# Feed-forward stage: inverse deviations on GpSimd, and the turn back between the value products

## What was changed

GpSimd now computes the inverse deviations, in fourteen dependent operations (the seed in one operation in place of two, each Newton step in four in place of three). Moments of tile b+2 are taken ahead of the norm of tile b+1, so the deviations have a whole cycle; `st`, `mv` and `rs` become double. Turns go to PSUM banks 0 and 1, turns back to bank 2, the output product to bank 3, gate products to 4 and 5 in alternation, value products to 6 and 7. TensorE does the turn back of tile b+1 after the first value product of tile b, not after the third; VectorE adds to the residual after the gate products, not before.

```diff
     def tensor(self, pe):
         def norm(b):
-            pe.wait_ge(s["put"], o + b)
-            flip4(pe, ps[:, 0, :], lambda c: self.R[:, b, 128 * c:128 * c + 128], self.ident, s["turned"])
+            pe.wait_ge(s["normed"], o + b - 1)
+            flip4(pe, ps[:, b % 2, :], lambda c: self.R[:, b, 128 * c:128 * c + 128], self.ident, s["turned"])
         def back(b):
             pe.wait_ge(s["normed"], o + b + 1)
-            flip4(pe, ps[:, 0, :], lambda c: self.HN[:, b % 2, c, :], self.ident, s["flipped"])
+            pe.wait_ge(s["put"], o + b)
+            flip4(pe, ps[:, 2, :], lambda c: self.HN[:, b % 2, c, :], self.ident, s["flipped"])
         norm(0)
+        norm(1)
         back(0)
         self.weights(pe)
         for b in range(NB + 1):
-            if b + 1 < NB:
-                norm(b + 1)
             if b < NB:
                 pe.wait_ge(s["put"], o + b + 1)
                 for n, m in enumerate(self.M):
-                    pe.wait_ge(s["gate"], 3 * (o + b - 1) + n + 1)
-                    pe.e.matmul(ps[0:m, 2 + n, :], ...
+                    at = 3 * b + n
+                    pe.wait_ge(s["gate"], 3 * o + at - 1)
+                    pe.e.matmul(ps[0:m, 4 + at % 2, :], ...
+            if b + 2 < NB:
+                norm(b + 2)
             if b:
...
             if b < NB:
                 for n, m in enumerate(self.M):
-                    pe.wait_ge(s["hid"], 3 * (o + b - 1) + n + 1)
-                    pe.e.matmul(ps[0:m, 5 + n, :], ...
+                    if n == 1 and b + 1 < NB:
+                        back(b + 1)
+                    at = 3 * b + n
+                    pe.wait_ge(s["hid"], 3 * o + at - 1)
+                    pe.e.matmul(ps[0:m, 6 + at % 2, :], ...
-            if b + 1 < NB:
-                back(b + 1)

+    def gpsimd(self, g):
+        s, o = self.s, NB * self.layer
+        for b in range(NB):
+            k = b % 2
+            x, y, t = self.vt[:, :], self.rs[:, k, :], self.tmp[:, :]
+            g.wait_ge(s["stats"], o + b + 1)
+            g.wait_ge(s["normed"], o + b - 1)
+            g.settle()
+            g.step(g.e.tensor_scalar(x, self.mv[:, k, :, 1], 1e-5, None, ALU.add))
+            g.settle()
+            g.step(g.e.tensor_scalar(y.bitcast(I32), x.bitcast(I32), -0.5, 1597463007.0, ALU.mult, ALU.add))
+            for last in (False, False, True):
+                g.settle()
+                g.step(g.e.tensor_tensor(t, y, y, ALU.mult))
+                g.settle()
+                g.step(g.e.tensor_tensor(t, t, x, ALU.mult))
+                g.settle()
+                g.step(g.e.tensor_scalar(t, t, -0.5, 1.5, ALU.mult, ALU.add))
+                g.settle()
+                ins = g.e.tensor_tensor(y, y, t, ALU.mult)
+                if last:
+                    ins.then_inc(s["root"], 1)
+                else:
+                    g.step(ins)
+            g.wait_ge(s["root"], o + b + 1)

     def vector(self, v):
+        def stats(b):
+            k = b % 2
+            v.wait_ge(s["turned"], o + b + 1)
+            v.wait_ge(s["stats"], o + b - 1)
+            for c in range(NT):
+                v.step(v.e.bn_stats(self.st[:, k, c, :], ps[:, k, 128 * c:128 * c + 128]))
+            v.settle()
+            v.wait_ge(s["root"], o + b - 1)
+            for c in range(NT):
+                ins = v.e.bn_aggr(self.mv[:, k, c, :], self.st[:, k, c, :])
+            ins.then_inc(s["stats"], 1)
         def norm(b):
             k = b % 2
+            v.wait_ge(s["root"], o + b + 1)
+            v.wait_ge(s["flipped"], o + b - 1)
+            v.wait_ge(s["stats"], o + b + 1)
...
+        stats(0)
+        stats(1)
         norm(0)
         self.weights(v)
         for b in range(NB + 1):
+            if b + 2 < NB:
+                stats(b + 2)
             if b + 1 < NB:
                 norm(b + 1)
+            if b < NB:
+                (three gate products, at HH from bank 6 + at % 2)
             if b:
                 (residual of tile b - 1)
-            if b < NB:
-                (three gate products)
```

More of the change, by code:

```diff
@@ L701, in signals @@
     def signals(cls, k):
-        names = ("turned", "flipped", "upg", "upr", "done", "put", "gate", "normed", "hid", "radd")
+        names = ("turned", "flipped", "upg", "upr", "done", "put", "gate", "normed", "hid", "radd", "stats", "root")
         return {n: k.sem(f"ffn_{n}") for n in names}
@@ L715, in __init__ @@
         self.GG, self.HH = sb("f_gg", [128, 2, 3, T]), sb("f_hh", [128, 2, 3, T])
-        self.st, self.mv = sb("f_st", [128, NT, 6]), sb("f_mv", [128, NT, 2])
-        self.vt, self.rs, self.tmp = sb("f_vt", [128, NT]), sb("f_rs", [128, NT]), sb("f_tmp", [128, NT])
+        self.st, self.mv = sb("f_st", [128, 2, NT, 6]), sb("f_mv", [128, 2, NT, 2])
+        self.vt, self.rs, self.tmp = sb("f_vt", [128, NT]), sb("f_rs", [128, 2, NT]), sb("f_tmp", [128, NT])
     def sync(self, sp):
@@ L753, in tensor @@
                 for n, m in enumerate(self.M):
-                    pe.wait_ge(s["gate"], 3 * (o + b - 1) + n + 1)
-                    pe.e.matmul(ps[0:m, 2 + n, :], self.W1[:, 341 + 128 * n:341 + 128 * n + m], self.HT[:, b % 2, :],
+                    at = 3 * b + n
+                    pe.wait_ge(s["gate"], 3 * o + at - 1)
+                    pe.e.matmul(ps[0:m, 4 + at % 2, :], self.W1[:, 341 + 128 * n:341 + 128 * n + m], self.HT[:, b % 2, :],
                                 start=True, stop=True).then_inc(s["upg"], 1)
+            if b + 2 < NB:
+                norm(b + 2)
             if b:
@@ L760, in tensor @@
                     pe.wait_ge(s["hid"], 3 * (o + b - 1) + n + 1)
-                    ins = pe.e.matmul(ps[:, 1, :], self.W2[0:m, n, :], self.HH[0:m, (b - 1) % 2, n, :],
+                    ins = pe.e.matmul(ps[:, 3, :], self.W2[0:m, n, :], self.HH[0:m, (b - 1) % 2, n, :],
                                       start=(n == 0), stop=(n == 2))
@@ L765, in tensor @@
                 for n, m in enumerate(self.M):
-                    pe.wait_ge(s["hid"], 3 * (o + b - 1) + n + 1)
-                    pe.e.matmul(ps[0:m, 5 + n, :], self.W1[:, 128 * n:128 * n + m], self.HT[:, b % 2, :],
+                    if n == 1 and b + 1 < NB:
+                        back(b + 1)
+                    at = 3 * b + n
+                    pe.wait_ge(s["hid"], 3 * o + at - 1)
+                    pe.e.matmul(ps[0:m, 6 + at % 2, :], self.W1[:, 128 * n:128 * n + m], self.HT[:, b % 2, :],
                                 start=True, stop=True).then_inc(s["upr"], 1)
-            if b + 1 < NB:
-                back(b + 1)
     def scalar(self, a):
@@ L778, in put @@
             a.wait_ge(s["upr"], 3 * (o + b - 1))
-            a.e.activation(self.HT[:, b % 2, :], ps[:, 0, :], ACT.Identity, bias=self.lb[:, 0:1],
+            a.e.activation(self.HT[:, b % 2, :], ps[:, 2, :], ACT.Identity, bias=self.lb[:, 0:1],
                            scale=self.lg[:, 0:1]).then_inc(s["put"], 1)
@@ L786, in scalar @@
                 a.wait_ge(s["hid"], 3 * (o + b - 1))
-                a.e.activation(self.GG[0:m, b % 2, n, :], ps[0:m, 2 + n, :], ACT.Gelu,
+                a.e.activation(self.GG[0:m, b % 2, n, :], ps[0:m, 4 + (3 * b + n) % 2, :], ACT.Gelu,
                                bias=self.b1[0:m, 1, n:n + 1]).then_inc(s["gate"], 1)
@@ L795, in norm @@
         def norm(b):
             k = b % 2
-            v.wait_ge(s["turned"], o + b + 1)
+            v.wait_ge(s["root"], o + b + 1)
+            v.wait_ge(s["flipped"], o + b - 1)
+            v.wait_ge(s["stats"], o + b + 1)
             for c in range(NT):
[L799 to L810, removed]
+                ins = v.e.tensor_scalar(self.HN[:, k, c, :], ps[:, k, 128 * c:128 * c + 128], self.mv[:, k, c, 0:1],
+                                        self.rs[:, k, c:c + 1], ALU.subtract, ALU.mult)
@@ L815, in vector @@
         for b in range(NB + 1):
+            if b + 2 < NB:
+                stats(b + 2)
             if b + 1 < NB:
                 norm(b + 1)
+            if b < NB:
+                for n, m in enumerate(self.M):
+                    at = 3 * b + n
+                    v.wait_ge(s["upr"], 3 * o + at + 1)
+                    v.wait_ge(s["gate"], 3 * o + at + 1)
+                    v.wait_ge(s["done"], o + b - 1)
+                    v.e.scalar_tensor_tensor(self.HH[0:m, b % 2, n, :], ps[0:m, 6 + at % 2, :], self.b1[0:m, 0, n:n + 1],
+                                             self.GG[0:m, b % 2, n, :], ALU.add, ALU.mult).then_inc(s["hid"], 1)
             if b:
@@ L820, in vector @@
                 for r, at in HALVES:
-                    ins = v.e.scalar_tensor_tensor(self.R[r, b - 1, at:T + at], ps[r, 1, :], self.b2[r, 0:1],
+                    ins = v.e.scalar_tensor_tensor(self.R[r, b - 1, at:T + at], ps[r, 3, :], self.b2[r, 0:1],
                                                    self.R[r, b - 1, at:T + at], ALU.add, ALU.add)
                 ins.then_inc(s["radd"], 1)
-            if b < NB:
```

(3 more changed lines are left out.)

## The program it belongs to

```python
h = shift_token(x)
mu = h.mean(-1, keepdims=True)
var = h.var(-1, keepdims=True)
h = (h - mu) / jnp.sqrt(var + 1e-05) * lg + lb
h = h @ w1 + b1                     # 128 -> 2 * 341
a, g = jnp.split(h, 2, axis=-1)
h = a * jax.nn.gelu(g, approximate=False)
x = x + h @ w2 + b2                 # 341 -> 128
```

## Where the time went without the edit

| what | before |
|---|---|
| median of 3 runs | 3196.48 us |
| profiled execution: time, span | 3192.22 us, 3190.4 us |
| share of busy time | PE 88%, DVE 75%, ACT 56%, POOL 40% |
| TensorE in 795 to 905 us (feed-forward of layer 0): busy, granted clock | 100.44 of 110 us, 0.99 |
| VectorE there; ScalarE; GpSimd | 92.44; 33.26; 0.00 us |
| VectorE in one cycle: 4 moments, 4 aggregates, 4 norms | 0.89, 0.38, 1.37 us |
| VectorE, the 12 operations from the added epsilon to the inverse deviation | 843.53 to 845.91 us |
| layer 0: end of the attention's residual, first put | 785.24, 792.63 us |

### Its profile

The page is one execution under the profiler, slowest core; times in us unless marked ns, Lnnn a source line. Parts: engine busy times, 40 slices in busy tenths (PEclk is TensorE's granted clock), DMA queues, the critical chain, the costliest instruction groups (busy, mean ns, idle before and its releaser), DMA issues.

```text
span 3190.4 us, 55549 instructions
## 1 busy us (share of the span) xinstructions
PE 2816.7 (88%) x20718; PEld 1521.5 (48%) x20844; DVE 2405.2 (75%) x5151; ACT 1792.1 (56%) x4719; POOL 1271.7 (40%) x1196
## 2 busy tenths in 40 slices
PE   4868999997986999998894999996699999999998
PEld 3734666664432666665342566663133333333332
DVE  8547898974877889894685666653888888888883
ACT  3325776764323777675223666652166676776676
POOL 0018989882006989894001111111132323323222
PEclk8988999999998999999897999997699999999999
DMA  6620111111000111111001111101343433424320
GB/s 147 142 73 19 30 36 25 36 25 31 1 21 13 25 36 25 36 25 36 7 1 53 37 40 40 34 14 42 100 127 84 113 102 98 117 78 122 87 82 15
DMA packets 165820, 173.55 MB, mean 54 GB/s; under 512 B 22123, under 2 KB 153365, under 8 KB 161045
## 3 DMA queue, kind: packets, MB, share of 16 engines
q1 hardware_dynamic: 156958, 162.66, 19.4%
q10 hardware_dynamic: 8592, 7.31, 0.7%
HBM read 85.27 MB, written 55.31 MB: 44 GB/s over the span
## 4 chain that ended last, share of the span: by engine, by line
PE 74%; DVE 12%; ACT 6%; issue 3%; DMA 2%; POOL 1%; SPq 1%; POOLq 0%; ACTq 0%; DVEq 0%
PE ps L492 7%; PE ps L1471 7%; PE ps L104 7%; PE ps L1446 6%; PE ps L1461 6%; PE ps L526 4%; PE ps L512 4%; PE ps L544 3%; PE ps L504 3%; PE ps L755 3%; PE ps L483 3%; PE ps L761 3%; PE ps L767 3%; DVE h_mx L1651 2%; ACT l_pm L566 2%
## 5 line engine op out<-in xcount | busy, mean ns | idle before, releaser
L1651 DVE TENSOR_REDUCE h_mx<-ps 128x1 f32<-128x512 f32 x1024 | 646.1, 682 | 68.7 <-PE ps L1446 68.6
L1576 ACT ACTIVATE h_pt<-ps 128x512 f32<-128x512 f32 x1024 | 549.0, 601 | 219.7 <-PE ps L1461 218.2
L566 ACT ACTIVATE l_pm<-ps,l_nmx 128x128 f32<-128x128 f32 x1024 | 360.6, 379 | 206.2 <-DVE l_nmx L639 206.2
L1446 PE MATMUL ps<-h_ks,h_qs 96*128 96x512 bf16 x1024 | 397.4, 390 | 38.3 <-DMA h_ks<-in_ones 24.3
L1461 PE MATMUL ps<-h_qs,h_ks 96*128 96x512 bf16 x1024 | 386.8, 383 | 2.9 <-ACT h_pt L1576 2.6
L471 POOL TENSOR_TENSOR l_t<-l_t 128x1024 f32<-128x1024 f32 x128 | 302.5, 2363 | 58.9 <-DVE l_t L630 58.8
L492 PE MATMUL ps<-l_wq,R 128*128 128x512 f32 x512 | 262.1, 637 | 67.5 <-DVE l_t L630 43.2
L435 POOL TENSOR_TENSOR l_pm<-l_pm,l_rc 128x1024 f32<-128x1024 f32 x128 | 243.1, 1899 | 133.5 <-DVE l_rc L655 132.2
L1471 PE MATMUL ps<-h_pt,h_va 128*32 128x512 f32 x2048 | 272.4, 604 | 0.0
L464 POOL TENSOR_TENSOR l_t<-l_t,l_inv 128x1024 f32<-128x1024 f32 x128 | 243.7, 1904 | 0.0
L622 DVE TENSOR_TENSOR l_t<-ps,l_tc 128x512 f32<-128x512 f32 x256 | 171.6, 670 | 79.8 <-PE ps L492 79.0
(11 more groups left out here) (214 smaller groups left out, 5788.7 us busy)
## 6 DMA issues: line engine op xcount, KB each, us to landing
qk_scratch<-h_part SPq DMA_DIRECT2D x96, 384.0 KB, 3.5
h_qs<-qk_scratch SPq DMA_DIRECT2D x16, 1152.0 KB
h_ks<-qk_scratch SPq DMA_DIRECT2D x16, 1152.0 KB
c_w<-in_taps SPq DMA_DIRECT2D x16, 1024.0 KB, 7.6
l_vs<-l_vt SPq DMA_DIRECT2D x32, 512.0 KB, 5.7
l_vs<-l_vt SPq DMA_DIRECT2D x32, 384.0 KB, 3.7
a_xin<-in_x SPq DMA_DIRECT2D x16, 256.0 KB, 5.9
s_scratch<-m_s ACTq DMA_DIRECT2D x16, 256.0 KB, 6.1
```

Of the source, the lines that this page charges most:

```text
L566: ins = a.e.activation(self.PM[:, k, w8, :], ps[:, 4 + half, 128 * (w8 % 4):128 * (w8 % 4) + 128], ACT.Exp, bias=self.nmx[:, k, w8:w8 + 1] ...
L1446: pe.e.matmul(ps[:, at % 3, :], QS[0:KR, k, h, 128 * qt:128 * qt + 128], KS[0:KR, k, h, :], start=True, stop=True).then_inc(self.seen, 1)
L1576: a.e.activation(self.PT[:, key % 2, j, n, :], ps[:, 3 + at % 3, :], ACT.Exp, scale=1.0 / math.sqrt(8.0)).then_inc(self.exp, 1)
L1651: v.e.tensor_reduce(mx[:, b % 2, u:u + 1], ps[:, at % 3, :], AX, ALU.max, negate=True).then_inc(self.maxed, 1)
```

## On the chip

About level: a run takes 0.45% less time than it did.

The changed kernel takes 3178.47 us, the median of 6 runs (3176.57 to 3182.18), against 3193.52 us before (6 runs, 3185.9 to 3199.73). The ratio is 0.9955, 95% interval 0.994 to 0.9969: 15 us faster by the medians. The profiled execution took 3176.57 us, its span is 3174.8 us.

The account below looks back on a forecast made before the run. TensorE was taken to set the pace in both feed-forward stages. From 3196.5 us, 27 us came off for shorter cycles and 2 us were added for the layer starts: 3171.5 us, range 3165 to 3180.

Parts of the forecast that it names:

- The main cause: Feed-forward cycle: with the turn back after the first value product, two value products cover ScalarE's put (0.79 us); 9.69 to 8.8 us.
- the third gate product's wait: Gate products on TensorE: with two gate banks the third waits for the first Gelu, adding 0.15 us to the cycle.
- GpSimd's chain: Inverse deviations on GpSimd: fourteen dependent operations take at most 5.3 us, probably 4, hidden in a cycle of 8.8.
- The feared 0.75 us for each operation: Way to end slower (slower: 0.03): GpSimd, sharing time with VectorE, needs 10.5 us for its chain, which sets the cycle; 3221 us.
- VectorE keeps up: VectorE in each cycle: 6.2 us of work in 8.8; norm done some 0.6 us before TensorE wants it.
- the count of cycles: Feed-forward stages: the gain of 0.9 us per cycle counted for 15 cycles and 2 layers, 27 us.
- The start of the layer: First put of each layer: GpSimd's chain, not hidden, takes 4 to 5 us instead of 2.4; 1 us net per layer.

## Review

### Why the prediction was right in direction and too large

**The main cause, right.** Before, each of 32 tiles had TensorE idle through ScalarE's put (0.79 us) between turn back and gate products. With the turn back after the first value product, two value products (1.72 us) cover the put. The cycle fell from 9.69 to 8.76 us, forecast 8.8. The 0.15 us that the forecast added for the third gate product's wait came out too (2.73 us for 2.58). Two kernels show what the gain needs. With the turn back put last again, and all else kept, the cycle was 10.11 us and the kernel took 3216.68 us, 25 more than the kernel before in those runs (3191.69): the put stood in the cycle again with 0.87 us, and three products through two PSUM banks cost 0.47 us more than in the changed kernel. With the inverse deviations put back on VectorE, in one place, and the turn back kept between the products, it was 9.62 us and 3197.88 us. The place of the turn back makes the gain possible; GpSimd makes the norm ready in time. In these two kernels neither gives the gain alone. That no order of VectorE could do without GpSimd is not shown.

**GpSimd's chain, right.** The chain of fourteen operations was forecast at 4 to 5.3 us and hidden; it took 3.9 us and ended 4.6 us before its use. The feared 0.75 us for each operation was about 0.20 us and a gap of 0.07 to 0.08. The Trainium skill, "SBUF — State Buffer", Who interferes with whom, holds that GpSimd and VectorE block each other only through a shared pair of ports, and that an operation of VectorE takes it in a two-port mode or with two SBUF inputs. The trace agrees as far as it goes: GpSimd's operations on two tensors last 199 to 203 ns in all 32 chains, with VectorE idle at the start of the stage or busy.

**VectorE keeps up, right.** Forecast was a slack of about 0.6 us between norm and turn back; it was 0.7 us to the turn back, and 0.3 us to the load of its first weights.

**Where it was wrong: the count of cycles, and the end left out.** The prediction counted the gain of 0.9 us for 15 cycles in each layer. Only 14 had it, 12.9 us in layer 0. The first cycle lost 2.0 us in layer 0, where 0.9 of gain was counted. It has no output product, so TensorE came early to a turn back whose norm stood behind the next tile's moments; the norm put ahead, in that iteration alone, made the cycle 2.0 us shorter. The rest is the first gate products, which ran 1.0 us longer at the low clock (5.19 for 4.20 us). In layer 1 they took 5.17 for 5.00 us and the cycle lost 1.2, so that part is not shown to come from the change. The end lost 2.5, and had no term in the sum: with the residual now behind VectorE's gate products, the last output product waited 2.3 us for a residual that before had been done early. With that one residual put ahead the stage was 1.9 us shorter in each layer, and the kernel took 3173.03 us. The forecast of 12.5 us per layer thus became 8.0 and 9.1, so 17 for 25 us; the medians give 15, and the interval of the ratio allows 10 to 19. The sum started from 3196.5 us, three runs of the kernel before; six runs give 3193.52. By this luck the time came out 7 us above the forecast, while the gain was 10 us below it.

**The start of the layer, the path in part wrong.** The first put was forecast 2 to 3 us later, 1 us net, by a chain of 4 to 5 us instead of 2.4; those figures make 1.6 to 2.6. The chain took 3.9 us. The put ended 9.63 us after the attention's residual where it had been 8.18, so 1.4 us later, and with the second turn out of the way the first gate product started 0.4 us later (0.2 in layer 1). The forecast took the put to wait for VectorE's chain. But before, it waited for a parameter transfer that landed 0.3 us after the turn back was done (792.56 and 792.29 us), and this hid some of the longer chain.

**What stays open.** Part of the 15 us lies outside the changed stage and moves from run to run. The attention before it is the same code in all six profiles, and its residual ended between 780.72 us and 789.76 us. So the two small edits, one norm put ahead of the moments and one residual put ahead of the gate products, are judged by the length of the stage in the trace, not by their medians. Not tested is a smaller change: given a PSUM bank of its own, which another product would have to give up, the next tile's turn could run during ScalarE's put. By an estimate from the cycle before, this would take up to the 0.66 us of that turn off the 9.69 us, without GpSimd. What made the clock fall in one kernel and not in the other, after equal idle stretches, stays open.

### What to carry to other kernels

A wait that recurs in each cycle can go away when the work ahead of it is issued early enough for other products to cover it; check that the data for that work is ready by then, or the wait only changes its engine. Sum the first and the last cycle on their own: an order that has slack in the steady state may have none where one of its products is missing. A few microseconds taken out of a stage can be lost again to TensorE's clock at its next idle stretch, so read the stage's length as well as the wait that was removed.

### What the runs showed that was not expected

- GpSimd does an elementwise operation on 128x4 in 0.19 to 0.23 us, with 0.07 to 0.08 us between dependent ones; VectorE's take 0.16 to 0.17 with 0.03 to 0.04 between. For such tiny operations GpSimd is only about 1.4 times slower (0.28 us for 0.20 each).
- An idle stretch of TensorE of 2.27 us before the last output product left the granted clock at 1.00 in the changed kernel. With the first norm put ahead of the moments, the stretch was 2.27 us as well, and the clock was 0.50 when the product began, in both layers. The product took 2.86 us and 4.51.
- Three gate and three value products, each through two PSUM banks, waited for 0.15 us in a cycle of the changed kernel. With the turn back put last again they waited for 0.62: 0.21 is the third value product, which no longer had the turn back ahead of it, and 0.41 is the third gate product, with TensorE idle just before the three.
